# Normed rows on 64 array rows, two token tiles to a transpose, and every key tile spread by TensorE

## The diff under test

The normed rows keep 63 of their entries and a column of ones in place 63; the weights that they meet get column 63 subtracted from the others, and the bias in its place. A row so takes 64 places instead of 65, and two tiles of tokens share 128 partitions: one transpose for both, one value product for both, logits from one half of the array rows, and two slice sums on the two halves of the array columns. The folding of the weights is done on GpSimd (`folded`) and with four small products in the front (`fold_top`, `fold_bot`). The attention output has its own tile `att` instead of `xa`. The keys of span 3 are spread by TensorE as those of spans 1 and 2 are.

```diff
-    "attn": [("qk_w", P), ("v_w", V), ("proj_w", V)],
+    "attn": [("qk_w", P), ("v_w", V), ("proj_w", V), ("fold_top", P), ("fold_bot", P)],
...
-        xa = sb("xa", [P, TILES, P])
-        att = xa
-        xT = sb("xT", [P, T])
+        xa = sb("xa", [P, TILES, V])
+        att = sb("att", [P, 4, P])
+        turned = sb("turned", [P, T])
+        xT = turned[:, 0:TILES // 2 * P].rearrange("p (u t) -> p u t", t=P)
+        attT = turned[:, TILES // 2 * P:TILES // 2 * P + SPAN]
...
-        SUMS_AT = (23, 25, 27, 29)
+        SUMS_AT = (24, 28)
...
-                   (2, 0, 0): 13, (2, 0, 1): 14, (2, 1, 0): 16, (2, 1, 1): 17}
+                   (2, 0, 0): 13, (2, 0, 1): 14, (2, 1, 0): 16, (2, 1, 1): 17,
+                   (3, 0, 0): 21, (3, 0, 1): 22, (3, 1, 0): 24, (3, 1, 1): 25}
...
-                if c == SPANS - 1:
-                    keys_in(c, 5, 1)
-                    keys_in(c, 3, 2)
-                    keys_in(c, 0, 3)
...
+            def folded(dst, src, shape, sem):
+
+                nc.gpsimd.tensor_tensor(dst[..., 0:V - 1], src[..., 0:V - 1],
+                                        src[..., V - 1:V].to_broadcast(shape + [V - 1]), ALU.subtract).then_inc(sem, 1)
+                nc.gpsimd.tensor_copy(dst[..., V - 1:V], src[..., V:V + 1]).then_inc(sem, 1)
+
+            pool.wait_ge(S["ffn_in"], 32)
+            wx = W["wxT"].rearrange("p (a i) -> p a i", a=4)
+            for e in range(2):
+                folded(wx2[:, :, e, :], wx, [P, 4], S["wx_ok"])
+            pool.wait_ge(S["fx_in"], 16)
+            folded(fx2.rearrange("p (h i) -> p h i", h=H), fxT.rearrange("p (h i) -> p h i", h=H), [DF, H], S["fx_ok"])
...
+                    for i, fold in enumerate((W["fold_top"], W["fold_bot"])):
+                        mm(bank(6)[:, (1 + i) * P:(2 + i) * P], fold, W["qk_w"], start=(i == 0), stop=False,
+                           skip_group_check=True)
+                        mm(bank(6)[:, 3 * P + i * V:3 * P + (i + 1) * V], fold, W["v_w"], start=False, stop=False,
+                           skip_group_check=True)
...
-                    for i in range(2):
-                        mm(bank(5 + i)[0:DF, :], w_qk, fxT[:, i * 4 * P:(i + 1) * 4 * P], start=True, stop=True
-                           ).then_inc(S["gf_mm"], 1)
+                    mm(bank(5)[0:DF, :], w_qk, fx2, start=True, stop=True).then_inc(S["gf_mm"], 1)
...
-                        t = mm(bank(6 + h // 4)[:, h % 4 * P:(h % 4 + 1) * P], gF[:, h * P:(h + 1) * P],
-                               fxT[:, h * P:(h + 1) * P], start=(h % 4 == 0), stop=(h % 4 == 3),
-                               skip_group_check=True)
+                        t = mm(bank(6)[0:V, h * V:(h + 1) * V], gF[:, h * V:(h + 1) * V], fx2[:, h * V:(h + 1) * V],
+                               start=(h == 0), stop=(h == H - 1), skip_group_check=True)
...
+            def rows_of_pairs(c, b):
+
+                for u in range(2):
+                    t = tr(bank(b)[:, u * P:(u + 1) * P],
+                           xa[:, 4 * c + 2 * u:4 * c + 2 * u + 2, :].rearrange("p e v -> p (e v)"), ident)
+                return t
...
-                mm(bank(b), W["qk_w"], xT[:, c * SPAN:(c + 1) * SPAN], start=True, stop=True).then_inc(S["qk_mm"], 1)
+                for e in range(2):
+                    t = mm(bank(b).rearrange("p (u e t) -> p u e t", u=2, e=2)[:, :, e, :], qv[:, e * P:(e + 1) * P],
+                           xT[:, 2 * c:2 * c + 2, :], start=(e == 0), stop=(e == 1), skip_group_check=True)
+                t.then_inc(S["qk_mm"], 1)
...
-                for s in range(4):
-                    t = mm(bank(b)[:, s * V:(s + 1) * V], xT[:, (4 * c + s) * P:(4 * c + s + 1) * P], W["v_w"],
-                           start=(s == 0), stop=(s == 3), skip_group_check=True)
+                for u in range(2):
+                    t = mm(bank(b)[:, u * P:(u + 1) * P], xT[:, 2 * c + u, :], qv[:, 2 * P:3 * P],
+                           start=(u == 0), stop=(u == 1), skip_group_check=True)
...
-                if c == 0 and J // 4 < SPANS - 1:
+                if c == 0:
                     pe.wait_ge(S["k_ok"], key_tiles(J // 4, g, pr))
-                elif c == 0:
-                    pe.wait_ge(S["k_in3"], 16 * 6)
...
-                mm(bank(b), xT[:, k * P:(k + 1) * P], wc[:, :], start=True, stop=True).then_inc(S["slog_mm"], 1)
+                rows = slice(k % 2 * V, (k % 2 + 1) * V)
+                mm(bank(b), xT[rows, k // 2, :], wc[rows, :], start=True, stop=True).then_inc(S["slog_mm"], 1)
...
-                t = mm(bank(UNDER)[0:V + 1, :], xa[:, k, 0:V + 1], wn[:, s, :], start=(s == 0), stop=(s == 3))
-                if s == 3:
+                for e in range(2):
+                    t = mm(ps[e * V:(e + 1) * V, UNDER, :], xa[:, k + e, :], wn[:, s + e, :], start=(s == 0), stop=(s == 2))
+                if s == 2:
                     t.then_inc(S["z_mm"], 1)
...
-                keep_clock(7, 16)
+                keep_clock(7, 12)
...
-                v.tensor_copy(xT[:, c * SPAN:(c + 1) * SPAN], bank(b)).then_inc(S["x2T_ok"], 1)
+                v.tensor_copy(xT[:, 2 * c:2 * c + 2, :], bank(b)[:, 0:2 * P].rearrange("p (u t) -> p u t", u=2)
+                              ).then_inc(S["x2T_ok"], 1)
...
-                link(v.memset(zT[V:P, :], 0.0))
```

More of the change, by code:

```diff
@@ L180, in tower @@
         vals = sb("vals", [P, TILES, HG, VS])
[L182 to L186, removed]
+        FX = H * (V + 1)
+        folds = sb("folds", [DF, FX + 3 * H * V + DF])
+        fxT = folds[:, 0:FX]
+        fx2, gF, w_vo = (folds[:, FX + i * H * V:FX + (i + 1) * H * V] for i in range(3))
+        w_qk = folds[:, FX + 3 * H * V:FX + 3 * H * V + DF]
         Qs = sb("Qs", [P, SPANS, HEAD_PAIRS, SPAN], BF16)
@@ L201, in tower @@
         wc = sb("wc", [P, H * G])
-        vo_fold = sb("vo_fold", [P, H * V])
-        qk_fold = [pk["early"][:, 0:4 * P], pk["mlp"][:, 0:4 * P]]
+        vo_fold = sb("vo_fold", [V, H * V])
+        qk_fold = pk["early"][0:V, 0:H * V]
         m8 = sb("m8", [P, 4, H + 1])
         s8 = sb("s8", [P, 4, H])
-        zsum = sb("zsum", [V + 1, H * G])
+        zsum = sb("zsum", [P, H * G])
         norm_r = sb("norm_r", [P, 4])
         Pf = prob[:, :, :, :].rearrange("p a b t -> p (a b t)")
-        zT = Pf[:, 0:512]
-        uT = Pf[:, 512:1024]
+        zT = Pf[0:V, 0:512]
+        uT = Pf[0:V, 512:1024]
         vo = Pf[0:G, 1024:1536]
-        zq = Pf[:, 1536:1536 + 4 * (V + 1)].rearrange("p (a f) -> p a f", a=4)
+        zq = Pf[:, 1536:1536 + 4 * V].rearrange("p (a f) -> p a f", a=4)
         sa = Pf[:, 2560:2816]
@@ L477, in _ @@
                     pe.wait_ge(S["fold_ok"], 1)
+                    pe.wait_ge(S["attn_in"], 16)
                     mm(bank(5)[0:DF, :], W["w_vT"], W["w_out"], start=True, stop=True).then_inc(S["vo_mm"], 1)
-                    mm(bank(6)[0:DF, 0:DF], W["w_qT"], W["w_kT"], start=True, stop=True).then_inc(S["qk2_mm"], 1)
+                    for i, fold in enumerate((W["fold_top"], W["fold_bot"])):
[3 more added lines that the diff above has]
+                           skip_group_check=True)
+                    mm(bank(6)[0:DF, 0:DF], W["w_qT"], W["w_kT"], start=False, stop=True, skip_group_check=True
+                       ).then_inc(S["qk2_mm"], 1)
                 if r == 1:
@@ L487, in _ @@
                        skip_group_check=True).then_inc(S["sq_mm"], 1)
-                    pe.wait_ge(S["fx_in"], 16)
+                    pe.wait_ge(S["fx_ok"], 2)
                     pe.wait_ge(S["pick_ok"], 2)
-                    for i in range(2):
-                        mm(bank(5 + i)[0:DF, :], w_qk, fxT[:, i * 4 * P:(i + 1) * 4 * P], start=True, stop=True
-                           ).then_inc(S["gf_mm"], 1)
+                    mm(bank(5)[0:DF, :], w_qk, fx2, start=True, stop=True).then_inc(S["gf_mm"], 1)
                 for j in range(DIST):
@@ L521, in _ @@
                 if r == 0:
+                    pe.wait_ge(S["wx_ok"], 4)
                     for a in range(4):
-                        mm(bank(7)[:, a * 2 * G:(a + 1) * 2 * G], W["wxT"][:, a * P:(a + 1) * P], W["slice2"],
+                        mm(bank(7)[:, a * 2 * G:(a + 1) * 2 * G], wx2[:, a, :, :].rearrange("p e i -> p (e i)"), W["slice2"],
                            start=(a == 0), stop=False, skip_group_check=True)
@@ L530, in _ @@
                     for h in range(H):
-                        t = mm(bank(5)[:, h * V:(h + 1) * V], fxT[:, h * P:(h + 1) * P], w_vo[:, h * V:(h + 1) * V],
+                        t = mm(bank(5)[0:V, h * V:(h + 1) * V], fx2[:, h * V:(h + 1) * V], w_vo[:, h * V:(h + 1) * V],
                                start=(h == 0), stop=(h == H - 1), skip_group_check=True)
@@ L574, in rows_turned @@
                     pe.wait_ge(S["k_ok"], key_tiles(c - 1, 1, 1))
-                for s in range(4):
-                    t = tr(bank(b)[:, s * P:(s + 1) * P], xa[:, 4 * c + s, :], ident)
-                t.then_inc(S["x_T"], 1)
```

(80 more changed lines are left out.)

56 lines of the change are left out of this document (24 added, 32 removed).

## What the kernel has to compute

```python
h = tok(x)                                    # (2048, 64)
h = h + attn(layernorm(h), ...)
h = h + ffn(layernorm(h), ...)

# attn: 8 heads of 8 channels
qkv = x @ qkv_w + qkv_b
attn = softmax(q * scale @ k.T + bias_by_distance)
out = (attn @ v) @ proj_w + proj_b

# ffn: 8 heads, 64 slices each
w = softmax(((x @ W_x + b_x) @ W_slice + b_slice) / temp)   # slice weights of each token
slice_token = einsum(x @ W_fx + b_fx, w) / (w.sum(tokens) + 1e-5)
out_slice = softmax(slice_token @ W_q @ (slice_token @ W_k).T * scale) @ (slice_token @ W_v)
out = einsum(out_slice, w) @ W_out + b_out
```

## Baseline

| | us |
|---|---|
| median of 3 runs | 406.57 |
| lowest and highest | 402.44, 408.39 |
| profiled execution, its own time | 407.26 |
| its span in the profile | 405.4 |

### One profiled run, no edit

How to read it: one execution, slowest core, us unless ns; L and a number is a source line. 1 busy time by engine, 2 the same in 40 slices (tenths; PEclk the granted TensorE clock), 3 DMA queues, 4 the chain that set the end, 5 groups by cost and what they waited for, 6 DMA issues and landing times.

```text
span 405.4 us, 6370 instructions
## 1 busy us (share of the span) xinstructions
PE 364.3 (90%) x2446; PEld 145.0 (36%) x2446; DVE 163.0 (40%) x536; ACT 290.6 (72%) x366; POOL 29.7 (7%) x32
## 2 busy tenths in 40 slices
PE   5689889769889839999999999999999999989994
PEld 5467788612112201232231132222122222136961
DVE  4547537856564600133450024451014352027641
ACT  1135458577855648999999999999999999942321
POOL 1700003000000000000220000120000121000300
PEclk9999989989997997999999999999999999999998
DMA  8600000002010020000000000000000000000002
GB/s 241 148 2 0 2 1 2 1 0 59 20 45 35 16 81 21 2 2 0 2 0 2 0 2 2 1 2 1 2 0 2 0 2 2 0 1 2 2 2 57
DMA packets 5170, 7.69 MB, mean 19 GB/s; under 512 B 2448, under 2 KB 3856, under 8 KB 5136
## 3 DMA queue, kind: packets, MB, share of 16 engines
q1 hardware_dynamic: 5136, 7.23, 6.3%
HBM read 5.52 MB, written 1.70 MB: 18 GB/s over the span
## 4 chain that ended last, share of the span: by engine, by line
PE 69%; DVE 11%; ACT 8%; issue 6%; DMA 3%; SPq 0%; DVEq 0%; ACTq 0%
PE ps L674 24%; PE ps L656 13%; ACT prob L1513 7%; PE ps L713 4%; PE ps L424 4%; PE ps L732 3%; PE ps L724 2%; PE ps L498 2%; PE ps L876 2%; PE ps L616 2%; DMA Ks<-parts_dram 2%; PE ps L699 1%; PE ps L517 1%; DVE Ks L1117 1%; PE ps L817 1%
## 5 line engine op out<-in xcount | busy, mean ns | idle before, releaser
L1513 ACT ACTIVATE prob<-ps 128x1024 f32<-128x1024 f32 x256 | 241.5, 1076 | 32.5 <-PE ps L656 32.3
L674 PE MATMUL ps<-prob,vals 128*25 128x512 f32 x1024 | 139.4, 618 | 0.3 <-ACT prob L1513 0.3
L656 PE MATMUL ps<-Qs,Ks 64*128 64x512 bf16 x512 | 83.0, 390 | 12.3 <-DMA Ks<-parts_dram 6.6
L656 PEld LDWEIGHTS ps<-Qs,Ks 64*128 64x128 bf16 x512 | 18.4, 94 | 103.4 <-ACT prob L1513 55.6
L408 POOL TENSOR_TENSOR wn<-wn,s 128x512 f32<-128x512 f32 x15 | 15.6, 1042 | 297.9 <-DVE s L1212 297.9
L674 PEld LDWEIGHTS ps<-prob,vals 128*25 128x25 f32 x1024 | 18.9, 102 | 50.6 <-issue 35.6
L424 PE MATMUL ps<-pack_early 128*128 128x128 f32 x218 | 30.2, 291 | 4.5 <-DMA pack_early<-in_early 4.3
L424 PEld LDWEIGHTS ps<-pack_early 128*128 128x128 f32 x218 | 28.5, 205 | 5.8 <-DMA pack_early<-in_early 4.3
L1211 DVE TENSOR_REDUCE s<-wn 128x8 f32<-128x512 f32 x16 | 10.9, 678 | 22.9 <-ACT wn L1502 22.9
L713 PE MATMUL ps<-wc,xT 128*128 128x512 f32 x32 | 17.2, 635 | 0.0
L1229 DVE TENSOR_TENSOR zsum<-zsum,ps 65x512 f32<-65x512 f32 x2 | 1.4, 684 | 31.1 <-PE ps L732 31.1
(11 more groups left out here) (234 smaller groups left out, 355.6 us busy)
## 6 DMA issues: line engine op xcount, KB each, us to landing
parts_dram<-parts SPq DMA_DIRECT2D x9, 128.0 KB
pack_msg<-in_msg SPq DMA_DIRECT2D x1, 682.0 KB, 7.4
pack_ffn<-in_ffn SPq DMA_DIRECT2D x1, 612.0 KB, 8.4
Qs<-parts_dram SPq DMA_DIRECT2D x6, 96.0 KB
pack_corner<-in_corner SPq DMA_DIRECT2D x1, 516.0 KB, 11.1
xT<-in_ids SPq DMA_DIRECT2D x2, 256.0 KB, 5.2
out<-prob SPq DMA_DIRECT2D x2, 256.0 KB, 3.8
pack_early<-in_early SPq DMA_DIRECT2D x1, 393.5 KB, 3.5
```

The costliest lines, as they stand in the source:

```text
L656: t = mm(bank(2 * score_buf(s) + i), Ks[rows, J // 4, pair, J % 4 * P:(J % 4 + 1) * P], Qs[rows, c, pair, :], start=True, stop=True)
L674: t = mm(ps[32 * j:32 * j + VM, PV_BANK, :], vals[:, J, j, VW * g:VW * g + VM], prob[:, s, j % 2, :], start=(n == SPAN_STEPS * c), stop=(n ...
L1513: a(prob[:, s % PROBS, :, :], ps[:, b:b + 2, :], ACT.Exp).then_inc(S["exp_done"], 1)
```

## Timing with the edit

Run time went down by 3.8%.

The changed kernel took 389.69 us (median of 4 runs, 387.76 to 391.51); the kernel before, with one more run beside them, 404.76 us. The ratio is 0.962, 95% interval 0.952 to 0.972: faster by about 15 us. The profiled execution took 391.4 us, its span is 389.5 us. A run more than 1.5% above the fastest of the same kernel counts as slow and is left out of every ratio here, though not of the medians and ranges; among the experiments that is one run of the kernel before (409.57 us) and one of the second experiment (402.70 us).

The account below looks back on a forecast made before the run. Bounds: the last keys from DRAM in span 0, TensorE else ScalarE in spans 1 to 3, matmul and eviction chains outside. Gains of 6.5, 6.0, 1.5, 2.0 and 1.2 sum to 17.2 us: 389.4 us, 8 in 10 between 384 and 395.

Parts of the forecast that it names:

- The way to fail that the forecast called the strongest: Spread keys arrive as late as the DMA did, ScalarE limits later spans: some 6 us left, about 400.5; within 2%: 0.05.
- Keys: Span 0, last keys by TensorE: step 24 starts 5.4 us earlier, clock gives 2, later spreads cost 1; net 6.5 us.
- Slice sums and second norm: Spans 1 to 3: paired sums bring eight steps to ScalarE's pace, 1.8 us a span, 2.0 with half the transposes; 6.0.
- Span 0 outside the keys: Span 0's transposes, copies and value products, partly hidden behind VectorE: 1.5 us gained.
- Front: Ahead of the spans: key fold 2.34 to about 1 us, query-key fold and evictions halve, GpSimd folds hide; 2.0 us.
- Tail: After the spans: shorter transposes and copy, four clock-keeping products fewer; 1.2 us gained.

Follow-up runs that it names:

- the second experiment: The changed kernel with span 3's keys sent through DRAM again and 26 unneeded TensorE products in the wait for them: median 395.13 us, ratio to before 0.973.

## Afterwards

### Why the prediction was right

The main cause of the 15 us is that TensorE and ScalarE no longer stand still for the last keys: steps 20 to 26, the attention steps around the arrival of these keys, fell from 19.53 to 12.86 us. Done alone in the old kernel, spreading these keys by TensorE took the same steps to 13.20 us and the kernel from 403.24 to 398.71 us; undone alone in the new kernel, it cost 5.15 us there and brought the kernel to 395.31 us. The second cause is the pairing of the slice sums: with them one at a time the kernel took 393.31 us, and its attention steps of spans 1 to 3 were 3.75 us longer. The smaller terms below are read from the traces alone; no run undid them one by one. The way to fail that the forecast called the strongest, spread keys that arrive as late as the transfer did, did not happen: no score product waited for one of these spreads.

**Keys: forecast 6.5 us, measured 6.3** (of the 6.67 us of these steps, 0.39 is the shorter value product in step 20). The forecast let step 24 start 5.4 us earlier, gave 2 us for a clock that stays up, and took off 1 us for two later spreads. The pieces hold too. Step 23 lost its pause, 8.04 to 1.82 us, and with the keys' way alone changed in the old kernel steps 20 to 23 took 8.94 us instead of 14.23, 5.3 less. The 2 us from the clock were a little high: steps 24 and 25 had 1.7 us of half clock, and filling the same wait with unneeded products removed it, with the pause unchanged. The four spreads cost 0.5, 0.5, 0.2 and 0.5 us, 1.6 in all, each the step's length over the 1.81 of ScalarE's pace; the first two lie before step 24, the other two came to 0.6 instead of about 1 us.

**Slice sums and second norm: forecast 6.0 us, measured 4.7.** This term was the worst sized. The forecast let the eight steps around the four sums of a span fall to ScalarE's pace, for 1.8 us a span. The four steps that had a sum do that, 4 x (2.24 - 1.81) = 1.72 us. But a pair still takes 1.01 us on TensorE, and the steps with one take 2.03 and 2.06 us instead of 1.81. Two pairs a span cost back 0.47 us. So 1.25 us a span, and 3.75 in all, which is also what undoing the pairing cost. On the average of four steps there was room: 0.54 us of scores and 0.99 of value products a step make 4 x 1.53 + 1.01 = 7.1 us of TensorE's time, under the 7.2 of four steps of ScalarE. From one pair to the next it was still 7.50 us (213.53 less 206.03), so the neighbouring steps do not take up the long one; why not was not tried. The shorter transpose of the second norm gives 0.32 us a span, where the forecast had 0.2. That two products on the two column halves run together was inferred from the last product's 16 matmuls in 7.02 us, and held: 12.9 us of TensorE apart, 6.5 in pairs. The Trainium skill, in the section Theoretical Speedup of the page TensorEngine Tiling (Array Packing), gives up to a factor of 2 where the small dimension is at most 64; the trace agrees, 12.9 to 6.5 us.

**Span 0 outside the keys: forecast 1.5 us, measured 1.2 in the steps that can be read.** The shorter transposes, copies and value products show in steps 5, 11, 18 and 20: 0.39, 0.22, 0.23 and 0.39 us. Steps 0 to 20 gained 2.3 us in the two profiles, of which the first three make 0.84; the other 1.5 lies in steps 3 and 13 to 15, where the profiles differ in the stretches at the lower clock: from 116 to 131 us, around steps 13 to 15, TensorE was granted 0.77 in the old kernel's profile and 0.89 in the new one's. Runs with the same TensorE code up to there differ by as much (0.66 and 0.77 with the old code, 0.77 to 1.00 with the new), so this part is not counted for the change; whether the change has a share in it stays open, and steps 3 and 15 hold lighter products too that can't be read beside it.

**Front: forecast 2.0 us, measured 1.3 on average.** The first exponential starts at 82.01 and 81.89 us in the two profiles with the old front, and at 80.61, 80.18, 80.82 and 80.96 us in the four with the new one. The forecast was a key fold of about 1 instead of 2.34 us, and half of the query-key fold and its evictions. The 1.3 us are a gain less a loss. From the first product of the message stage (L464, now L468) to the first exponential it took 59.3 us in both profiles with the old front and 57.1 in all four with the new: 2.1 us less, near the forecast. But that product, which the change leaves as it was, started at 22.6 and 22.7 us in the old and at 23.1 to 23.9 in the new; whether the change does that is not shown.

The 2.1 us are not made as forecast either. What the forecast put at nothing are the four small products that fold the query, key and value weights on TensorE. They stand ahead of the first message products, which waited only for VectorE before and now wait for TensorE. This is the chain of the changed kernel there (start us, length us, what): L483 and L489 are the two weight products that stood there before, L485 and L487 the four new ones, and the message products (L507) follow at once.

```profile
25.96 1.00 PE ps L483 x2
26.96 0.42 PE ps L485 x2
27.38 0.17 PE ps L487 x2
27.55 0.28 PE ps L485 x2
27.82 0.17 PE ps L487 x2
28.00 0.26 PE ps L489 x2
28.25 2.35 PE ps L507 x10
```

The four take 1.04 us, and ScalarE's copy of what they make (`qv`) holds TensorE up by another 0.3 us. The query-key fold gives back 1.3 us. The key fold did leave the chain, as forecast, but the stretch around it got 2.2 us shorter (from 54.51 to 62.45 us before, from 55.35 to 61.07 after), and part of that is the clock. This is the old chain there:

```profile
57.15 2.34 PE ps L538 x16
59.49 1.15 PE ps L424 x4
60.64 0.43 PE ps L546 x2
```

From 58 to 62 us TensorE was granted 0.57 in the old kernel's profile and 1.00 in the new one's; the four records that took 1.15 us here take 0.45 in the old kernel's tail at full clock. Both profiles with the old front show this fall, none of the four with the new. So the 2.1 us come near the forecast's 2.0 partly by luck: it left out the four products and this fall, which work against each other. GpSimd's folds do hide, as forecast: no wait of TensorE in the front is put down to them.

**Tail: forecast 1.2 us, 0.9 in the profile.** From the start of the last step to the end it was 48.2 us before and 47.3 after. The last 4.7 us before and 4.0 after are the writing of the output, which the change leaves alone (4.2 in the kernel before with the keys by TensorE). Up to there it was 43.5 us in both profiles with the old tail and 43.2 in the changed kernel's. In the changed kernel's profile the clock fell for part of it, here in a window of that run (columns: length, busy time of PE, PEld, DVE, ACT, POOL, granted clock, DMA):

```profile
366.00:371.00 5.00, 4.93 (x40) 4.20 (x40) 2.07 (x7) 0.58 (x1) 0.00 (x0) 0.66 0.01 3
```

Three runs with the same tail (the two with keys from DRAM and the one with the sums apart) had no such stretch in it and took 42.2 us up to the writing of the output and 46.2 to 46.3 in all. So the change gives the tail 1.3 us, and in the profile of the changed kernel a fall of the clock took back about 1.1. The forecast named transposes, a copy and four clock-keeping products fewer; but up to the end of the sums only 0.35 us were gained. About 0.9 us come from the products of the folded weights with the slices' sums, now on 64 array rows, which it did not name: in the three runs without the fall, 1.85 us (L837) became 1.07, and 1.02 (L842) became 0.88. The number held, its reason only in part.

So the total, 389.4 us forecast and 389.69 measured, is closer than its terms, and that is luck. The gain was forecast as 17.2 us; the two profiles differ by 15.9, the medians by 15.1, or by 16.9 from the 406.57 us that the forecast started from. The sums came out 1.3 us smaller and the front 0.7; in the two profiles, a clock that fell for less of span 0 made good 1.5 us of it. The gain in the medians is 2.1 us short of the forecast, and the start of 406.57 was 1.8 us above the median that the kernel before has with its fourth run: the two errors cancel.

### What to carry to other kernels

A transfer that the whole kernel waits for is worth more than its own length: behind the pause of about 6 us the first two steps ran at the lower clock too, and lost another 1.7 us. Where the engine that waits can make the data itself in slots that the schedule already has (here 0.75 us each under four steps), price the whole pause against those slots, step by step. When paired products bring a stretch from one engine's pace to another's, price the pair that is left as well: it can still make its own step longer. And put new preparation work where the engine was waiting anyway; four products that look free cost their 1.04 us if they stand ahead of what others wait for.

### What the runs showed of the hardware

TensorE's clock moved the time of the same code by microseconds from run to run. This is one stretch, 116 to 131 us, in six profiles: before, after, the changed kernel with keys by DRAM, the same with the clock kept, the kernel before with keys by TensorE, and the changed kernel with its sums apart.

```profile
116.00:131.00 15.00, 13.30 (x74) 3.40 (x67) 8.81 (x35) 8.43 (x10) 0.00 (x0) 0.77 0.17 53
```

```profile
116.00:131.00 15.00, 12.88 (x76) 2.69 (x76) 9.94 (x44) 9.69 (x10) 0.00 (x0) 0.89 0.19 54
```

```profile
116.00:131.00 15.00, 12.91 (x77) 2.72 (x77) 9.90 (x43) 9.69 (x10) 0.00 (x0) 0.89 0.18 53
```

```profile
116.00:131.00 15.00, 13.86 (x73) 2.90 (x76) 8.63 (x35) 8.53 (x10) 0.00 (x0) 0.77 0.17 54
```

```profile
116.00:131.00 15.00, 13.31 (x65) 3.47 (x57) 7.30 (x27) 7.10 (x8) 0.00 (x0) 0.66 0.17 53
```

```profile
116.00:131.00 15.00, 12.68 (x86) 3.08 (x90) 10.07 (x44) 10.15 (x11) 0.00 (x0) 1.00 0.17 51
```

The columns are length, busy time (with the count) of PE, PEld, DVE, ACT and POOL, granted clock, DMA share and GB/s. The first and the fifth have the same TensorE code up to there, and so have the other four; each group shows more than one granted clock, with ScalarE busier in the 15 us where it was higher. Steps 0 to 20 took 56.4 and 58.0 us in the first group, and from 52.2 to 55.8 in the second. Such differences are larger than the smaller terms of this study, so those were read from stretches of the trace and not from single totals. A granted clock between 0.5 and 1.00 is a stretch that lay partly at 2.4 GHz and partly at 1.2 GHz. What TensorE did before one such fall is known: it stood still for about 6 us for the keys and was granted 0.58 behind that, and where the same wait was filled with 26 unneeded products the clock behind it stayed at 1.00. Why the same code met a longer fall in one run than in another was not tried.
